# Per-head layernorm statistics moved into the scan, the output projection cut into two token halves, and one relaxed buffer wait

**Trace summary.** How to read it: one execution, slowest core, us unless ns; L and a number is a source line. 1 busy time by engine, 2 the same in 40 slices (tenths; PEclk the granted TensorE clock), 3 DMA queues, 4 the chain that set the end, 5 groups by cost and what they waited for, 6 DMA issues and landing times. The chain is left out here.

```text
span 1143.9 us, 16067 instructions; the slowest of 8 cores (1123.1 to 1143.9 us)
## 1 busy us (share of the span) xinstructions
PE 953.1 (83%) x4497; PEld 608.0 (53%) x4497; DVE 865.7 (76%) x2279; ACT 556.3 (49%) x1513; POOL 675.8 (59%) x751
## 2 busy tenths in 40 slices
PE   1678777779999994588889888898878988888998
PEld 1223232258888884155556555555644655456484
DVE  4999999768888885689996898888887787754110
ACT  4988888346665562355554555443443343212110
POOL 6577768245445550667784669958898797521000
PEclk9987879889999998699995999999998999788999
DMA  3522231122938655755544346456555644039100
GB/s 92 165 85 100 69 106 65 47 73 93 266 129 222 179 154 160 220 118 170 157 149 145 118 140 224 170 157 185 173 178 158 185 155 130 31 136 346 56 1 18
DMA packets 117320, 157.93 MB, mean 138 GB/s; under 512 B 5760, under 2 KB 96992, under 8 KB 111856
## 3 DMA queue, kind: packets, MB, share of 16 engines
q1 hardware_dynamic: 115216, 138.55, 39.8%
q10 hardware_dynamic: 2016, 18.35, 4.9%
HBM read 129.97 MB, written 26.92 MB: 137 GB/s over the span
## 5 line engine op out<-in xcount | busy, mean ns | idle before, releaser
L1315 ACT ACTIVATE sc_X<-sc_pX,sc_mask 64x16 f32<-64x16 f32 (+4 forms) x768 | 138.7, 274 | 95.5 <-PE sc_pC L1176 92.3
L245 POOL TENSOR_SCALAR f_lev<-f_m,f_less,f_half_of 128x1024 uint16<-128x1024 int32 (+2 forms) x102 | 143.8, 1460 | 63.5 <-DVE f_m L357 63.5
L546 POOL TENSOR_TENSOR pr_wl<-ab_w,pr_wh 128x512 fp32r<-128x512 f32 x80 | 103.3, 1302 | 96.4 <-ACT pr_wh L618 96.4
L1237 PE MATMUL sc_pW<-sc_busy 128*128 128x512 bf16 x480 | 141.8, 406 | 15.8 <-POOL sc_mask_t L1027 15.8
L271 PE MATMUL f_pgu<-f_xnT,f_lev 128*128 128x512 f32 (+1 forms) x176 | 100.6, 737 | 35.0 <-DVE f_lev L380 35.0
L723 DVE SCALAR_TENSOR_TENSOR pr_y<-pr_pp,pr_cw,pr_y 128x511 f32<-128x511 f32 (+1 forms) x144 | 95.0, 660 | 30.9 <-ACT pr_y L645 27.5
L593 PE MATMUL pr_pp<-pr_xh,pr_wl 128*128 128x512 f32 (+2 forms) x320 | 114.3, 357 | 0.0
L593 PE MATMUL pr_pp<-pr_xh,pr_wh 128*128 128x512 f32 (+2 forms) x320 | 111.1, 347 | 0.0
L593 PE MATMUL pr_pp<-pr_xl,pr_wh 128*128 128x512 f32 (+2 forms) x320 | 111.0, 347 | 0.0
L320 ACT ACTIVATE f_lev<-f_m,f_half_of,f_less 128x1024 uint16<-128x1024 int32 (+2 forms) x68 | 92.5, 1462 | 0.1
L271 PEld LDWEIGHTS f_pgu<-f_xnT,f_lev 128*128 128x128 f32 (+1 forms) x176 | 40.4, 235 | 94.8 <-issue 62.8
(11 more groups left out here) (217 smaller groups left out, 2362.7 us busy)
## 6 DMA issues: line engine op xcount, KB each, us to landing
sc_Gr<-gk_d SPq DMA_DIRECT2D x64, 448.0 KB, 8.5
ab_w<-in_W ACTq DMA_DIRECT2D x14, 1280.0 KB, 6.2
sc_Gq<-gq_d SPq DMA_DIRECT2D x8, 2048.0 KB, 7.7
sc_Ab<-al_d SPq DMA_DIRECT2D x14, 1024.0 KB, 4.7
sc_b<-b_d SPq DMA_DIRECT2D x16, 512.0 KB, 6.3
f_idx<-in_idx SPq DMA_DIRECT2D x15, 512.0 KB, 4.3
ou_gu<-gu_d SPq DMA_DIRECT2D x1, 5504.0 KB, 38.9
gu_d<-f_lev SPq DMA_DIRECT2D x10, 512.0 KB, 2.9
```

Of the source, the lines that this page charges most:

```text
L245: pool.tensor_scalar(words[:, h::2], m0[u][:, 0:w], less[:, j, h:h + 1], half_of[:, j, 0, h:h + 1], ALU.mult, ALU.add).then_inc(side_done, 1)
L546: pool.tensor_tensor(wl[h % 2][:, i, :, :], w[h % 2][:, i, :, :], wh[h % 2][:, i, :, :].bitcast(F32), ALU.subtract)\
L1237: pe.matmul(pW[:, :], busy[:, 0:P], busy[:, :], start=True, stop=True)
L1315: ins = act.activation(dst[..., n, :], src[..., n, :], ACT.Copy, scale=mask_[:, n:n + 1])
```

**Starting point.**

| | us |
|---|---|
| Time, median of 3 runs | 1148.69 (1145.81 to 1210.4) |
| The profiled execution's own time | 1145.61 |
| Its span (slowest core, core 5) | 1143.9 |
| Spans of the 8 cores | 1123.1 to 1143.9 |
| Granted clock of the 8 cores | 0.925 to 0.954 |
| Busy on core 5: PE, DVE, ACT, POOL | 953.1, 865.7, 556.3, 675.8 |

**Task.**

```python
# x: (4, 512, 512); H = 16 heads, DQ = DV = 128
x = x + 0.5 * ffn(layernorm(x))
x = x + attn(layernorm(x))
x = x + 0.5 * ffn(layernorm(x))

def attn(x):
    q, k, v = (silu(causal_conv(x @ W.T)) for W in (Wq, Wk, Wv))     # k also * DQ ** -0.5
    a, beta = sigmoid(x @ Wa.T + ba), sigmoid(x @ Wb.T + bb)
    # per head, one token after the other
    S = S * a_t[:, None] - (b_t * (S @ k_t - v_t))[:, None] * k_t[None, :]
    o_t = S @ q_t
    # per token and head, over the 128 channels of the head
    mu = o.mean(-1); var = ((o - mu) ** 2).mean(-1)
    o = (o - mu) * rsqrt(var + 1e-5) * ln_w + ln_b
    return (o * sigmoid(x @ Wg.T)) @ Wo.T
```

**Change tried.** In the scan, for each piece of `o` but the last: the mean on TensorE at step p == 4 of the next super-block, centring on VectorE in the last block of that super-block, the square on ScalarE and the sums of squares on TensorE one super-block later (one super-block further for the copy to `ve`; six of eight pieces have it, the seventh is centred in the scan and squared later, the eighth is done wholly in the last stage). `pU`, a PSUM bank, serves them and the state update in turn. The wait of the loads for `z_mm` becomes one lower: for the product of super-block c - 2 and not of c - 1. The buffers `X` are packed by the width in use. In the last stage `Wo` comes in four loads, and spreading, gating and projection are ordered by halves of tokens.

```diff
@@ def scan @@
                     if is_q(c - 2):
                         for g in range(GR):
-                            sp.wait_ge(z_mm[g], c - 1)
+                            sp.wait_ge(z_mm[g], c - 2)
...
                 else:
                     after(pe, s_sum[1], SUMS * c - 1)
+                    after(pe, c_done, nq(c))
...
+            def u_free(c):
+                for g in range(GR):
+                    pe.wait_ge(s_sum[g], min(SUMS * (c - 1) + 1, SUMS * (LAST - 1)))
+            def mean(c):
+                u_free(c + 1)
+                after(pe, e_done, nq(c))
+                pe.wait_ge(o_step, nq(c) + 1)
+                pe.matmul(pU[:, :], avg[:, :], o[:, nq(c), :, :].rearrange("p n t -> p (n t)"), start=True, stop=True).then_inc(m_done, 1)
+            def var(c):
+                u_free(c + 2)
+                pe.wait_ge(sq_done, nq(c) + 1)
+                for i in range(VC):
+                    last = pe.matmul(pU[:, i:i + 1], sq[:, :, :].rearrange("p n t -> p (n t)")[:, i * P:(i + 1) * P], avg[:, 0:1],
+                                     start=True, stop=True)
+                last.then_inc(v_done, 1)
...
+                    if p == 4 and c and is_q(c - 1):
+                        mean(c - 1)
+                    if p == 3 and c > 1 and is_q(c - 2):
+                        var(c - 2)
                     stay_busy((FILLQ if is_q(c) else FILLS)[p] * (not summed))
...
+            def square(c):
+                act.wait_ge(c_done, nq(c) + 1)
+                after(act, v_done, nq(c))
+                act.activation(sq[:, :, :], o[:, nq(c), :, :], ACT.Square).then_inc(sq_done, 1)
+            def keep_var(c):
+                act.wait_ge(v_done, nq(c) + 1)
+                act.activation(ve[:, nq(c) * VC:(nq(c) + 1) * VC], pU[:, 0:VC], ACT.Copy).then_inc(e_done, 1)
...
+                    if p == 0 and c > 1 and is_q(c - 2):
+                        square(c - 2)
+                    if p == 3 and c > 1 and is_q(c - 2):
+                        keep_var(c - 2)
...
+            def centre(c):
+                oc = o[:, nq(c), :, :].rearrange("p n t -> p (n t)")
+                dve.wait_ge(o_step, nq(c) + 1)
+                dve.wait_ge(m_done, nq(c) + 1)
+                dve.tensor_tensor(oc, oc, pU[:, :], ALU.subtract).then_inc(c_done, 1)
...
+                put(c > 0 and is_q(c - 1), (3, "second", 1), centre, c - 1)
@@ def out_ffn @@
-            sp.dma_start(wo[:, :, :], Wo).then_inc(w_in, 16)
+            for i in range(WQ):                                  # WQ = 4
+                hs = slice(i * H // WQ, (i + 1) * H // WQ)
+                sp.dma_start(wo[:, hs, :], Wo[:, hs, :]).then_inc(wo_in[i], 16)
...
-            stay_busy(FILL0, po[1])
-            for c in range(C + 1):
-                if c < C:
-                    mean(c)
-                    stay_busy(FILL1, po[1])
-                if c:
-                    var(c - 1)
-                    stay_busy(FILL1, po[1])
-            pe.wait_ge(w_in, 16)
-            for c in range(C):
-                spread(c)
+            mean(C - 1)
+            stay_busy(FILL0, po[1])
             for t in range(TO):
+                for c in range(C // TO):
+                    spread(C // TO * t + c)
+                    stay_busy(FILL1 * (t == 0), po[1])           # FILL1: 1 -> 3
+                for c in range(C - LATE, C * (t == 0)):          # LATE = 2
+                    var(c)
                 pe.wait_ge(og_done, C * (t + 1) // TO)
                 for h in range(H):
+                    if t == 0 and h % (H // WQ) == 0:
+                        pe.wait_ge(wo_in[h * WQ // H], 16)
                     last = pe.matmul(po[t][:, :], og[:, h, t * P:(t + 1) * P], wo[:, h, :], start=(h == 0), stop=(h == H - 1))
                 last.then_inc(p_done, 1)
...
-            for c in range(C):
-                centre(c)
-                if c % (C // 2) == C // 2 - 1:
-                    dve.wait_ge(v_done, c + 1)
-                    h = slice((c + 1 - C // 2) * COLS, (c + 1) * COLS)
-                    dve.tensor_scalar(ve[:, h], pr[:, h], EPS * D, None, ALU.add).then_inc(e_done, 1)
+            known = (C - LATE) * COLS
+            dve.tensor_scalar(ve[:, 0:known], ve[:, 0:known], EPS * D, None, ALU.add).then_inc(e_done, 1)
+            centre(C - 1)
             dve.wait_ge(g_in, 16)
-            for c in range(C + 1):
-                if c < C:
-                    scale(c)
-                if c:
-                    gate(c - 1)
+            for half in range(TO):
+                lo, hi = C // TO * half, C // TO * (half + 1)
+                if half:
+                    dve.wait_ge(v_done, LATE)
+                    dve.tensor_scalar(ve[:, known:], pr[:, known:C * COLS], EPS * D, None, ALU.add).then_inc(e_done, 1)
+                for c in range(lo, hi + 1):
+                    if c < hi:
+                        scale(c)
+                    if c > lo:
+                        gate(c - 1)
```

More of the change, by code:

```diff
@@ L35 @@
 QSUP = (T - TL) // SUP
+VC = N * SUP // P
 def rows(o):
@@ L732, in _, with scan @@
             dve.tensor_tensor(gk[:, :, :, :], gk[:, :, :, :], mid(nbT[:, :, :], 3, BLK), ALU.mult).then_inc(g_scaled, 1)
-def scan(nc, k_d, v_d, a_d, q_d, b_d, gk_d, gq_d, o, al_d):
+def scan(nc, k_d, v_d, a_d, q_d, b_d, gk_d, gq_d, o, ve, al_d):
     with ExitStack() as ctx:
@@ L771, in scan @@
         wF = two("wF", [P, TG, D])
-        X = [s_.sb(f"X{g}", [CB, NB - 1, 2, HG * (SUP - BLK)]) for g in range(GR)]
+        XAT = [2 * HG * sum(SUP - (i + 1) * BLK for i in range(j)) for j in range(NB)]
+        X = [s_.sb(f"X{g}", [CB, XAT[NB - 1]]) for g in range(GR)]
         kx = s_.sb("kx", [P, NB, N, BLK])
@@ L780, in scan @@
         busy = s_.sb("busy", [P, 512], BF16)
+        avg = s_.sb("avg", [P, P])
+        sq = s_.sb("sq", [P, N, SUP])
         mask = s_.sb("mask", [CB, HG])
@@ L805, in scan @@
         om_done, last_done, o_mm, o_step = (sem(x) for x in ("om_done", "last_done", "o_mm", "o_step"))
+        m_done, c_done, sq_done, v_done, e_done = (sem(x) for x in ("m_done", "c_done", "sq_done", "v_done", "e_done"))
         block = ctx.enter_context(nc.Block())
@@ L1175, in correct @@
                 w = (1 + is_q(c)) * HG * (SUP - (j + 1) * BLK)
-                pe.matmul(pC[g][:, 0:w], wS[g][:, :], X[g][:, j, :, :].rearrange("p i x -> p (i x)")[:, 0:w],
+                pe.matmul(pC[g][:, 0:w], wS[g][:, :], X[g][:, XAT[j]:XAT[j] + w],
                           start=True, stop=True).then_inc(c_mm[g], 1)
@@ L1231, in o_sum_last @@
                     pe.wait_ge(s_sum[g], SUMS * (LAST - 1))
+                pe.wait_ge(c_done, nq(LAST))
                 o_sum(LAST, NB - 1, NB, pU, lambda s: (last_done, s + 1))
+            def u_free(c):
[13 more added lines that the diff above has]
+                last.then_inc(v_done, 1)
             def stay_busy(n):
@@ L1239, in _ @@
             pe.wait_ge(consts, CONSTS)
-            pe.wait_ge(busy_set, 1)
+            pe.wait_ge(busy_set, 2)
             stay_busy(FILL_START)
@@ L1324, in x_mask @@
                 split = lambda ap: ap.rearrange("p (i n t) -> p i n t", i=Q, n=HG)
-                masked(split(X[g][:, j, :, :].rearrange("p i x -> p (i x)")[:, 0:w]), split(pX[0:CB, 0:w]), mask, x_out)
+                masked(split(X[g][:, XAT[j]:XAT[j] + w]), split(pX[0:CB, 0:w]), mask, x_out)
             def xf_mask(c, g):
@@ L1504, in _ @@
             dve.memset(busy[:, :], 1.0).then_inc(busy_set, 1)
+            dve.memset(avg[:, :], 1.0 / D).then_inc(busy_set, 1)
             keys(dve, 0)
@@ L1575, in _, with out_ffn @@
             o_add(LAST, NB - 1, NB, pU)
-def out_ffn(nc, o, g_d, x1, out, Wo, lnw_d, lnb_d, gu_d, wd_d):
+def out_ffn(nc, o, ve, g_d, x1, out, Wo, lnw_d, lnb_d, gu_d, wd_d):
     with ExitStack() as ctx:
@@ L1591, in out_ffn @@
         sq = [s_.sb(f"sq{j}", [P, N, SUP]) for j in range(R)]
-        COLS = N * SUP // P
-        ve = s_.sb("ve", [P, C * COLS])
+        COLS, LATE = VC, 2
         rs = s_.sb("rs", [P, C * COLS])
@@ L1610, in out_ffn @@
         busy = s_.sb("busy", [P, 512], BF16)
-        FILL0, FILL1, FILL2 = 4, 1, 14
+        FILL0, FILL1, FILL2, WQ = 4, 3, 14, 4
         pm = s_.ps("pm", 2)
@@ L1619, in out_ffn @@
         ln_in = sem("ln_in")
-        g_in, w_in, gu_in, wd_in, x_in = (sem(n) for n in ("g_in", "w_in", "gu_in", "wd_in", "x_in"))
+        g_in, gu_in, wd_in, x_in = (sem(n) for n in ("g_in", "gu_in", "wd_in", "x_in"))
+        wo_in = s_.sems("wo_in", WQ)
         consts_done, m_done, c_done, sq_done, v_done = (sem(n) for n in ("consts_done", "m_done", "c_done", "sq_done", "v_done"))
@@ L1667, in mean @@
             def mean(c):
-                after(pe, c_done, c - 1)
-                pe.matmul(pm[c % 2][:, :], avg[:, :], flat(o[:, c, :, :]), start=True, stop=True).then_inc(m_done, 1)
+                pe.matmul(pm[0][:, :], avg[:, :], flat(o[:, c, :, :]), start=True, stop=True).then_inc(m_done, 1)
             def var(c):
```

(35 more changed lines are left out.)

**After the run.** New time over old: 0.9934, so faster.

| | before | after |
|---|---|---|
| Time, median of 23 runs each, us | 1151.7 | 1141.85 |
| The profiled execution's own time, us | 1145.61 | 1138.9 |
| Its span, slowest core, us | 1143.9 (core 5) | 1137.2 (core 3) |
| Scan, mean of 8 cores, us | 551.9 | 551.0 |
| Last stage, mean of 8 cores, us | 127.0 | 118.8 |

The ratio is 0.9934, with a 95% interval of 0.9909 to 0.9959. That is 7.6 us less, within 4.7 and 10.5. The medians are over all executions, while the ratio leaves out those in which one half of the chip ran at a lower clock than the other, so it is not the ratio of the medians. "Scan" is counted from the first load of keys to the first load of the last stage, "last stage" from there to the end of the core's span, one profiled execution each. So the whole gain of the profiled runs lies in the last stage (8.2 us).

A forecast was written before the change was run, and what follows sets the result against it. The prediction took the last stage's chain to run through the load of Wo, then eight spreads and two projections. From 1147 us before, less 9 (last stage) and 2 (scan), it forecast 1136 us, range 1124 to 1145.

The forecast's parts named there:

- 9 from the last stage: Last stage: second projection ends at 1067.4 instead of 1077.5, 10 us earlier, less 1 us for TensorE's clock.
- 2 from the scan: Scan: 7 us back from earlier loads of queries against 4.9 us of centrings on VectorE, net 2 us gained.
- within 2%: Whole kernel: the case of a time within 2% of the kernel before, chance 0.87.
- the seven centrings: Scan, VectorE: seven centrings of 0.7 us each add 4.9 us on the engine that leads there.
- loads of queries that start earlier: Scan: loads of queries start some 8 us earlier, giving 7 us back.
- VectorE's wait for the first correction: Scan: VectorE felt the late queries by only about 1 us per super-block, in the late first correction.
- One microsecond: Last stage: 1 us taken off in case TensorE's clock falls while it waits for the gates, near 1022 to 1027.
- the statistics hide under the load of Wo: Last stage: statistics run under the load of Wo, landing at 1038.96, so taking them out gains nothing by itself.
- no longer waiting for the whole of Wo: Last stage: spreads no longer wait for all of Wo; the first projection starts near 1033, after gates landing at about 1027.
- The slower side: Scan: in-order queues and a shared bank stall seven super-blocks 3 us each; with slow first-projection clock 1158 us.

**Why the prediction was right in direction and off in size.**

The forecast was 1136 us, 11 us under an assumed 1147 for the kernel before: 9 from the last stage, 2 from the scan. Measured were 1141.85 us against 1151.7, 0.66% or 7.6 us less (4.7 to 10.5). The time lies in the range that was given (1124 to 1145), and within 2% had been the likeliest case. But the forecast gain lies outside the measured interval: the sum was too large. The kernel before was itself 4.7 us slower than the 1147 us assumed.

**The main cause.** The kernel is faster because the output projection in the last stage starts earlier. The last stage went from 127.0 to 118.8 us (mean of 8 cores), while the scan stayed as it was (551.9 and 551.0). Before, the first projection started 30.4 to 36.1 us after the stage's first load, since the spreads stood behind the 4 MB of Wo, which landed at 20.0 to 25.1 us, and behind the statistics, which ended at 21.6 us. After, it starts at 14.6 to 20.4 us.

**Three parts make this gain only together.** With the statistics in the scan but the last stage in its old order, the stage took 127.1 us, and the ratio to the kernel before was 1.0005. With the new order but Wo in one load it took 126.1 us. With halves and quarters but the statistics back in the last stage it took 131.2 us, worse than before: the first spread then stands behind 21.6 us of means, squares and sums, and the second half's spreads come between the projections as well.

**The step that failed: what the scan gains.** The prediction took 2 us off for the scan: 4.9 us for the seven centrings on VectorE, against 7 us back from loads of queries that start earlier. The centrings were sized well, 4.7 us busy. The 7 us were not. Alone on the kernel before, the earlier loads shortened the scan's query phase (from its first load of queries to the last stage) from 337.0 to 332.5 us, 4.5 us. In the whole change they give back still less. With the early loads the query phase took 332.1 and 332.5 us in two kernels without statistics in the scan, and 335.3 to 338.3 (mean 337.1) in four kernels with them. So the scan nets 337.1 against 337.0 us, zero instead of minus 2. With the wait of the loads put back and the statistics kept it took 336.3 us, so that beside the statistics the earlier loads show no gain at all in the raw times. One profile of 8 cores stands behind that figure, and its mean granted clock was higher than before (0.974 against 0.962). Set to an equal clock, by a straight line through all 64 profiled cores, the earlier loads would be worth about 1.6 us there and the statistics would cost about 3; this is an estimate.

**The mechanism in the scan was wrong as well.** The prediction had the early loads cut VectorE's wait for the first correction of a super-block. With the early loads alone its wait for corrections did not move (35.1 and 34.8 us), nor did the waits over 2 us among them (10.1 and 10.8 us). VectorE's busy time fell instead, from 273.3 to 268.1 us, 4.4 of these 5.2 us in the decay of the state, since GpSimd worked less at the same moments. GpSimd itself got nothing: its wait for queries fell from 37.9 to 18.5 us, and its wait for the query grams rose from 7.6 to 23.7 us. With the statistics in the scan the decay is shorter with early loads too (22.6 us against 27.3 with late ones), but VectorE then waits longer (53.6 against 50.4 us). Why that time comes back as waiting is open.

**The last stage, step by step.** The gain of 9 us was 8.2. The prediction was worked out on core 5, one of the cores with slow loads, and had the first projection move from 35.4 to about 18.5 us after the stage's start, 17.0 us earlier; on the mean of the cores it moved from 33.0 to 16.4, 16.6 earlier. Between the starts of the two projections it had 20.7 us; measured 20.6. What was mis-sized is the clock. TensorE stands idle for 2.8 us ahead of the second projection, and on seven of eight cores the granted clock over its first 7 us was 0.76 or 0.77. With products of constants in that gap the clock stayed at 1.00, and the two additions stood 14.2 us apart instead of 15.9. One microsecond had been set aside for a drop of the clock, but for the wait for the gates, where hardly any came (the first projection took 14.00 us); 1.7 us were needed, at the later gap. The Trainium skill (TensorE: Matmul & The Clock Gate, "What's actually happening") says that the throttled state is the default and that activity releases it. The traces agree: early in the second projection, after the gap, the clock was at 0.50, while the projection ran it rose to 1.00, and with the gap filled it was 1.00 over its first 7 us.

**A wrong reason that did not change the sum: what bounds the last stage.** The prediction said that the statistics hide under the load of Wo, so that removing them gains nothing by itself (127.1 against 127.0 us), and that what gains is no longer waiting for the whole of Wo. That left out a second limit beside the first. Once Wo is off the path, the statistics would be next, at 21.6 us, well behind the gates at 9 to 13. On three of the eight cores before they were the limit already: Wo had landed at 20.0 to 21.0 us and the first spread started at 21.6. The sum did not suffer, since both were removed together.

**What is left between 11 and 7.6 us.** The scan took 2 us of it and the last stage 0.8. The mean span of the eight cores fell from 1132.9 to 1124.6 us in the two profiled runs, 8.3 us, inside the interval of the timed ratio. The metric is the slowest of eight cores, and cores differ by over 25 us in one run, partly by where the granted clock dips in the scan. How much of the last half microsecond is that was not settled.

**The slower side.** In-order queues and the shared PSUM bank stalled nothing visible. In the query phase with all parts VectorE waited 53.6 us, against 55.8 with the early loads alone.

**What to carry to other kernels.**

Before counting a gain from taking one wait off a path, list what becomes the next limit, in order of time: here Wo at 20 to 25 us, the statistics at 21.6, the gates at 9 to 13. Look at more than one core, since the first limit was not the same on all. If the limits lie close together, the parts of a change are worth nothing one by one and all of it together. When work is cut into halves, the work between the halves comes onto the chain, and the clock can drop while TensorE waits there, as it did on seven of eight cores; a few products of constants in that gap gave back 1.7 us. And an engine's wait that disappears at one load and comes back at the next has bought that engine nothing, though it may have changed what it collides with.

**What the runs showed of the hardware.**

The state's decay on VectorE, 128x1024 f32 with two inputs from SBUF, took 1.21 to 1.23 us in all 72 cases in which no GpSimd instruction ran beside it (four traces), and 4.20 us at one place where it ran beside GpSimd's 128x1024 product and small ones. Over 16 of them on one core the mean went from 1925 to 1436 ns when GpSimd's work was shifted in time, with no instruction changed. The Trainium skill (SBUF — State Buffer, "Who interferes with whom") says that a VectorE instruction with two SBUF inputs contends with a GpSimd instruction that reads SBUF. The traces agree, and show that it can be worth 4.4 us of a 337 us phase.

The same loads land at different times on the cores of one run, and the traces show a pattern. Take the cores in pairs, 0 and 1, 2 and 3, 4 and 5, 6 and 7. In all 32 pairs of the eight profiled runs the gates (2 MB) landed 7.8 to 9.5 us after their issue on the core that reached the last stage first, by its own time, and 10.2 to 12.4 us on the other. The whole of Wo landed 18.7 to 23.0 us after the stage's start on the first, and 23.2 to 25.7 us on the second. So the start of the first projection differs by up to 6 us between cores with the same program (14.6 to 20.4 us after the change). That the two cores of a pair share the way to memory would fit; no run here separates it.
